# Graph layer and routed experts on one core: earlier weight loads, one-pass words, reordered expert products, zero products in five waits

## The diff under test

The first two weight blocks of both layers, which were loaded once all adjacency blocks had been issued, are loaded in halves behind the adjacency blocks of windows 10 to 17, and the split biases are stored in window 6. The words come from six float32r products of 54 columns and a few VectorE instructions that pack them, where they were 28 float32 products. VectorE splits the first weight block in one place, ahead of its wait for the token list, and the second one before the first row tile. A layer's products run as four hi.hi, then four lo.hi, then four hi.lo, each group behind its own wait. TensorE multiplies a zero tile of 512 columns into unused banks 9, 3, 5, 8, 2 and 14 times in the waits between the stages.

```diff
+FIELD = 5
+NO_WORD = sum((E - 1) << FIELD * i for i in range(5))
+BIAS_OUT_IN, WEIGHTS_IN = 6, 10
...
-    put("word_of", np.concatenate([(mine - (E - 1)) * E ** i + starts * (i < 4) * 2 ** (20 + i) for i in range(5)], 1))
-    put("begin_of", (p % PAGES == 0)[:, None] * np.array([1, 2]))
+    put("word_of", np.concatenate([mine - (E - 1) + E * starts, mine - (E - 1),
+                                   (p % PAGES == 0)[:, None] * np.ones((1, 2))], 1))
...
+            def store_biases():
+                sp.wait_ge(bias_ok, 1)
+                for n in range(2):
+                    for h, half in enumerate((bias_hi, bias_lo)):
+                        sp.dma_start(bias_dram[n, :, h, :], half[32 * n:32 * n + E, :].bitcast(F32)).then_inc(bias_out, 16)
+            def first_weights(i):
+                n, e, h = i // 2 % 2, i // 4, i % 2
+                if not h:
+                    if e:
+                        sp.wait_ge(raw_in[n], e * 48)
+                    load_bias(n, e, slice(e * D, (e + 1) * D))
+                load_half(n, h, slice(e * P, (e + 1) * P), e)
             for n in range(2, STEPS + WINDOWS):
                 sp.wait_ge(adj_lo_ok, n - 1)
                 load_adj(n)
-                if n == STEPS + 14:
+                w = n - STEPS
+                if w == BIAS_OUT_IN:
+                    store_biases()
+                if w == WEIGHTS_IN:
+                    sp.wait_ge(bias_out, 64)
+                    sp.wait_ge(bias_zero, 2)
+                if WEIGHTS_IN <= w < WEIGHTS_IN + 8:
+                    first_weights(w - WEIGHTS_IN)
+                if w == 14:
                     give_gates(0)
-                if n == STEPS + 20:
+                if w == 20:
                     give_gates(1)
-            give_gates(2)
-            w_dram = (w1, w2)
-            HALF = C * D // 2
-            def load_layer(n, e, at, par, ring):
-                sp.dma_start(bias_row[n][0:2, ring].bitcast(F32), bias_dram[n, e]).then_inc(raw_in[n], 16)
-                for h in range(2):
-                    sp.dma_start(w_raw[:, n, par, h * HALF:(h + 1) * HALF],
-                                 w_dram[n][at, h * HALF:(h + 1) * HALF]).then_inc(raw_in[n], 16)
-            def load_static(n, e):
-                if e >= 1:
-                    sp.wait_ge(raw_in[n], e * 48)
-                if e >= 2:
-                    sp.wait_ge(split_lo[n], e - 1)
-                load_layer(n, e, slice(e * P, (e + 1) * P), e % 2, slice(e % 4 * D, (e % 4 + 1) * D))
-            sp.wait_ge(bias_ok, 1)
-            for n in range(2):
-                for h, half in enumerate((bias_hi, bias_lo)):
-                    sp.dma_start(bias_dram[n, :, h, :], half[32 * n:32 * n + E, :].bitcast(F32)).then_inc(bias_out, 16)
-            sp.wait_ge(bias_out, 64)
-            sp.wait_ge(bias_zero, 2)
-            for n, e in ((0, 0), (1, 0), (0, 1), (1, 1)):
-                load_static(n, e)
-            give_gates(3)
-            give_gates(4)
+            for b in range(2, 5):
+                give_gates(b)
...
+            pool.memset(idle_r[:, :].bitcast(F32), 0.0).then_inc(rounded, 1)
...
-            split_piece(0, 0, 0, 1)
...
             ins.then_inc(sel_ok, 1)
+            for piece in range(C):
+                split_piece(0, 0, piece, 1)
             dve.wait_ge(compact_mm, 1)
...
             dve.wait_ge(words_mm, 1)
-            dve.tensor_scalar(begins[:, :], words_ps[:, SLOTS // 2:SLOTS], 0.0, None, ALU.add)
-            dve.tensor_scalar(plan[:, :], words_ps[:, 0:SLOTS // 2], float(NO_WORD), None, ALU.add).then_inc(table_ok, 1)
-            for piece in range(1, C):
-                split_piece(0, 0, piece, 1)
+            link(dve.tensor_scalar(fields[:, :], words_ps, 0.0, None, ALU.add))
+            def field(kind, i):
+                at = kind * TAB + i
+                return fields[:, at:at + SLOTS].rearrange("p (n two) -> p n two", two=2)[:, :, 0]
+            dve.scalar_tensor_tensor(begins[:, :], field(2, 1), 2.0, field(2, 0), ALU.mult, ALU.add)
+            link(dve.scalar_tensor_tensor(words_f[:, :], field(1, 4), 2.0 ** FIELD, field(0, 3), ALU.mult, ALU.add))
+            for i in (2, 1, 0):
+                link(dve.scalar_tensor_tensor(words_f[:, :], words_f[:, :], 2.0 ** FIELD, field(0, i), ALU.mult, ALU.add))
+            dve.tensor_scalar(plan[:, :], words_f[:, :], float(NO_WORD), None, ALU.add).then_inc(table_ok, 1)
+            split(0, 1, 2)
...
             slot_x_lo(0, 0)
-            split(0, 1, 2)
             slot_x_lo(1, 1)
...
+            def keep_warm(bank, n):
+                for _ in range(n):
+                    pe.matmul(ps[:, bank, :], tri_r[:, :], idle_r[:, :], start=True, stop=True)
+            pe.wait_ge(rounded, 2)
...
             rank(3)
+            pe.wait_ge(acc_read, T - 1)
+            keep_warm(4, 9)
             finish_t(T - 1)
+            keep_warm(4, 3)
             router(T - 1)
             table(2)
             table(3)
+            keep_warm(4, 5)
             rank(4)
+            keep_warm(4, 8)
             pe.wait_ge(tab_rows_ok, 1)
             pe.wait_ge(acc_read, T)
             pe.wait_ge(xn_t_ok, T)
             last_table()
+            pe.wait_ge(logits_ok, T - 1)
+            keep_warm(0, 2)
             pe.wait_ge(tab_ok, 1)
             pe.wait_ge(sel_ok, 1)
             for h in range(2):
-                ins = pe.matmul(compact_ps, tab_sb[:, h, :], sel[:, h, :], start=h == 0, stop=h == 1)
+                ins = pe.matmul(compact_ps, tab_sb[:, h, :], sel[:, h, :].bitcast(F32), start=h == 0, stop=h == 1)
             ins.then_inc(compact_mm, 1)
-            PAIRS = SLOTS // 2
-            for at, name, count in ((0, "word_of", 5), (PAIRS, "begin_of", 2)):
-                for i in range(count):
-                    for h in range(2):
-                        col = 2 * i + h if name == "word_of" else i
-                        ins = pe.matmul(words_ps[:, at:at + PAIRS], const(name)[:, col:col + 1].to_broadcast([P, P]),
-                                        sel[:, h, i:i + 2 * PAIRS].rearrange("p (n two) -> p n two", two=2)[:, :, 0],
-                                        start=i == 0 and h == 0, stop=i == count - 1 and h == 1)
+            for kind in range(3):
+                for h in range(2):
+                    col = 2 * kind + h
+                    ins = pe.matmul(words_ps[:, kind * TAB:(kind + 1) * TAB], word_r[:, col:col + 1].to_broadcast([P, P]),
+                                    sel[:, h, :], start=h == 0, stop=h == 1)
             ins.then_inc(words_mm, 1)
...
-            def layer(dst, n, par, e, act_hi, act_lo, done):
+            def layer(dst, n, s, par, e, act_hi, act_lo, lo_ok, done):
+                at = [bass.ds((e & 1) * (C * D) + c * D, D) for c in range(C)]
+                pe.wait_ge(split_hi[n], e + 1)
                 pe.matmul(dst, two_rows[:, :], bias_row[n][:, bass.ds((e & 3) * D, D)], start=True, stop=False)
                 for c in range(C):
-                    at = bass.ds((e & 1) * (C * D) + c * D, D)
-                    pe.matmul(dst, act_hi[:, par, c * P:(c + 1) * P], w_hi[:, n, at], start=False, stop=False)
-                    pe.matmul(dst, act_lo[:, par, c * P:(c + 1) * P], w_hi[:, n, at], start=False, stop=False)
-                    ins = pe.matmul(dst, act_hi[:, par, c * P:(c + 1) * P], w_lo[:, n, at], start=False, stop=c == C - 1)
+                    pe.matmul(dst, act_hi[:, par, c * P:(c + 1) * P], w_hi[:, n, at[c]], start=False, stop=False)
+                pe.wait_ge(lo_ok, s + 1)
+                for c in range(C):
+                    pe.matmul(dst, act_lo[:, par, c * P:(c + 1) * P], w_hi[:, n, at[c]], start=False, stop=False)
+                pe.wait_ge(split_lo[n], e + 1)
+                for c in range(C):
+                    ins = pe.matmul(dst, act_hi[:, par, c * P:(c + 1) * P], w_lo[:, n, at[c]], start=False, stop=c == C - 1)
                 ins.then_inc(done, 1)
             def layer_1(s, par, e):
-                pe.wait_ge(x_lo_ok, s + 1)
-                pe.wait_ge(split_lo[0], e + 1)
-                layer(h_ps(par), 0, par, e, xt_hi, xt_lo, mm1)
+                pe.wait_ge(x_hi_ok, s + 1)
+                layer(h_ps(par), 0, s, par, e, xt_hi, xt_lo, x_lo_ok, mm1)
             def layer_2(s, par, e):
-                pe.wait_ge(g_lo_ok, s + 1)
-                pe.wait_ge(split_lo[1], e + 1)
+                pe.wait_ge(g_hi_ok, s + 1)
                 pe.wait_ge(y_ok, s + 1)
-                layer(y_ps(par), 1, par, e, gt_hi, gt_lo, mm2)
+                layer(y_ps(par), 1, s, par, e, gt_hi, gt_lo, g_lo_ok, mm2)
...
             pe.wait_ge(tok_ok, 1)
+            keep_warm(0, 14)
             rows_t(0, 0, 16)
             rows_t(1, 1, 16)
             layer_1(0, 0, 0)
```

More of the change, by code:

```diff
@@ L82 @@
 DENSE_BEHIND = {8: 0, 11: 1, 14: 2}
-NO_WORD = sum((E - 1) * E ** i for i in range(5))
+FIELD = 5
+NO_WORD = sum((E - 1) << FIELD * i for i in range(5))
+BIAS_OUT_IN, WEIGHTS_IN = 6, 10
 LN_EPS = 1e-5
```

(43 more changed lines are left out.)

## The program it belongs to

```python
# x: 2048 x 512, adj: 2048 x 2048
x = x + gnn(layernorm(x), adj)      # support = relu(quant(x) @ quant(weight)), quantized; adj @ support, scaled
xn = layernorm(x)
logits = xn @ Wr + br               # 16 experts
topk_w, topk_idx = top_k(softmax(logits), 2); topk_w /= sum(topk_w)
h = gelu(layernorm(xn @ W1[e] + b1[e]) * g1[e] + be1[e])
x = x + sum over the two chosen experts of topk_w * (h @ W2[e] + b2[e])
```

## Baseline

| what | value |
|---|---|
| median of 3 runs | 562.18 us (562.1 to 565.27) |
| profiled execution, its own time | 563.38 us |
| span of its trace | 561.6 us |
| PE (TensorE) busy | 499.5 us, 89% |
| DVE (VectorE) busy | 352.4 us, 63% |
| ACT (ScalarE) busy | 290.8 us, 52% |
| POOL (GpSimd) busy | 234.3 us, 42% |
| granted TensorE clock, 190 to 210 us | 1.00 |
| 210 to 215 us | 0.62 |
| 215 to 245 us | 0.50 |
| 384 to 388, 388 to 392 us | 0.66, 0.50 |
| 428 to 432, 432 to 436 us | 0.71, 0.86 |
| DMA, 120 to 135 and 135 to 150 us | 144 and 177 GB/s, busy share 0.45 and 0.52 |
| DMA, 210 to 215 us | 358 GB/s, busy share 0.99 |

### Profiler output for the unedited kernel

How to read it: one execution, slowest core, us unless ns; L and a number is a source line. 1 busy time by engine, 2 the same in 40 slices (tenths; PEclk the granted TensorE clock), 3 DMA queues, 4 the chain that set the end, 5 groups by cost and what they waited for, 6 DMA issues and landing times.

```text
span 561.6 us, 10545 instructions
## 1 busy us (share of the span) xinstructions
PE 499.5 (89%) x2384; PEld 405.3 (72%) x2385; DVE 352.4 (63%) x703; ACT 290.8 (52%) x488; POOL 234.3 (42%) x303
## 2 busy tenths in 40 slices
PE   1789999999999984788999999997997999999991
PEld 1568887788777763766887788886876888778881
DVE  5797855646667584477566667666766856666440
ACT  2664644434243413326567666765866766664440
POOL 5584502321625352244344444443434454444441
PEclk9999999999999995579999999997998999999996
DMA  8522215555444528138657776778498676534442
GB/s 303 198 76 75 84 50 193 198 168 188 130 174 152 187 77 312 41 125 286 164 126 194 187 203 154 180 195 216 123 299 213 158 218 152 146 60 78 77 81 46
DMA packets 33192, 88.29 MB, mean 157 GB/s; under 512 B 6064, under 2 KB 6208, under 8 KB 33040
## 3 DMA queue, kind: packets, MB, share of 16 engines
q1 hardware_dynamic: 18912, 56.53, 30.7%
q0 software_dynamic: 9648, 23.09, 20.9%
q10 hardware_dynamic: 4608, 8.39, 3.9%
HBM read 68.60 MB, written 19.40 MB: 157 GB/s over the span
## 4 chain that ended last, share of the span: by engine, by line
PE 51%; DVE 18%; ACT 8%; issue 7%; POOL 6%; DMA 4%; DVEq 2%; ACTq 1%; SPq 1%; POOLq 0%
PE ps L1407 10%; PE ps L1406 10%; PE ps L1408 10%; PE ps L1253 5%; PE ps L1240 4%; DVE w_lo L1172 3%; PE ps L1403 3%; PE ps L1426 3%; ACT w_hi L803 2%; POOL rstd L555 2%; DMA w_raw<-in_w 2%; DVE adj_lo L922 2%; ACT adj_hi L671 2%; PE ps L1398 2%; ACT xn L700 2%
## 5 line engine op out<-in xcount | busy, mean ns | idle before, releaser
L830 ACT ACTIVATE g_sb<-ps,be_sb,g_sb 128x128 f32<-128x128 f32 x160 | 60.1, 458 | 78.9 <-PE ps L1426 78.9
L598 POOL DMA_INDIRECT xg<-xn_rows,tok_i x45 | 49.9, 1110 | 105.2 <-ACT gate L809 66.3
L1172 DVE TENSOR_TENSOR w_lo<-w_raw,w_hi x58 | 68.5, 1222 | 28.1 <-ACT w_hi L803 19.5
L1270 PE MATMUL ps<-sup,adj_hi 128*128 128x512 f32 x192 | 78.3, 408 | 2.3 <-DVE adj_lo L922 2.3
L1270 PE MATMUL ps<-sup,adj_lo 128*128 128x512 f32 x192 | 75.3, 392 | 0.0
L631 POOL DMA_INDIRECT out<-y_sb,scat_i x39 | 64.3, 1649 | 16.3 <-issue 11.7
L1408 PE MATMUL ps<-w_lo,xt_hi 128*128 (+1 forms) x168 | 68.7, 409 | 0.0
L1407 PE MATMUL ps<-w_hi,xt_lo 128*128 (+1 forms) x168 | 68.6, 408 | 0.0
L1406 PE MATMUL ps<-w_hi,xt_hi 128*128 (+1 forms) x168 | 68.6, 408 | 0.0
L922 DVE SCALAR_TENSOR_TENSOR adj_lo<-adj_raw,small,adj_hi 128x1024 fp32r<-128x1024 f32 x32 | 40.7, 1273 | 39.6 <-ACT adj_hi L671 39.5
L1407 PE MATMUL ps<-w_hi,gt_lo 128*128 (+1 forms) x160 | 63.9, 399 | 0.0
(11 more groups left out here) (172 smaller groups left out, 1001.7 us busy)
## 6 DMA issues: line engine op xcount, KB each, us to landing
w_raw<-in_w SPq DMA_DIRECT2D x64, 512.0 KB
adj_raw<-in_adj_steps SPq DMA_DIRECT2D x32, 512.0 KB, 3.5
out<-x_sb ACTq DMA_DIRECT2D x16, 256.0 KB, 3.0
xn_rows<-xn ACTq DMA_DIRECT2D x16, 256.0 KB, 2.9
x_sb<-in_x SPq DMA_DIRECT2D x3, 1024.0 KB, 12.6
gw_raw<-in_gnn_w SPq DMA_DIRECT2D x1, 1024.0 KB, 5.1
x_sb<-in_x SPq DMA_DIRECT2D x2, 512.0 KB, 7.1
xg<-xn_rows,tok_i POOLq DMA_INDIRECT x45
```

Source lines behind the costliest of these rows:

```text
L598: return pool.indirect_dma_start(xg[:, s % 2, :], None, xn_rows, bass.IndirectOffsetOnAxis(ap=tok_i[:, s:s + 1], axis=0)).then_inc(gathere ...
L830: ins = act.activation(g_sb[:, par, c * P:(c + 1) * P], ht_ps(par)[:, c * P:(c + 1) * P], ACT.Gelu, scale=g1_sb[:, bass.ds(e_s * C + c, 1) ...
L1172: ins = dve.tensor_tensor(w_lo[:, n, at], w_raw[:, n, :, :].rearrange("p a n -> p (a n)")[:, at], w_hi[:, n, at].bitcast(F32), ALU.subtract)
L1270: ins = pe.matmul(acc_bank(t), part[:, n % 2, k * P:(k + 1) * P], sup[:, first_k + k, :], start=first_k + k == 0 and part is adj_hi, stop= ...
```

## Timing with the edit

| | before | changed |
|---|---|---|
| median | 562.99 us (4 runs, 562.1 to 565.27) | 550.2 us (4 runs, 549.26 to 550.45) |
| profiled execution, its own time; span | 563.38; 561.6 us | 550.24; 548.4 us |
| PE busy; DVE; ACT; POOL | 499.5; 352.4; 290.8; 234.3 us | 498.4; 353.4; 291.3; 233.0 us |
| last graph router starts (R) | 206.48 us | 208.31 us |
| second expert layer to run starts | 246.71 us, R + 40.2 | 237.34 us, R + 29.0 |

A forecast was written before the change was run, and what follows sets the result against it. TensorE was taken to wait on other engines in the transition, at half clock from 215 us, and to bound the expert stage apart from weight-change waits; 562.2 - 11.8 - 7.0 + 0.5 gave about 544 us, range 537.5 to 551.

The forecast's parts named there:

- Early weights: Transition: ScalarE's first split no longer holds xn_t's copy, about 3.8 us less; second split no longer holds the table copy, some 5 us.
- VectorE's hit values: Transition, last router: with the weights there, these are the next limit, ending at 213.8 us; about 3.8 us less.
- the forecast's two terms: Transition: about 3.8 us from the earlier last router, some 5 us from the wait ahead of the table transposes.
- The transition as a whole: From the last graph matmul to the expert stage: in all 11 to 12 us come off.
- Words: Transition: 28 products of 6.13 us become six under 1 us, but the first gather hangs on the token list.
- Zero products: Waits between the stages: they fit into idle time; no separate gain or cost was given.
- the steps around it at full clock: Transition, around the 4.13 us wait ahead of the table transposes: with that wait gone, some 5 us.
- Ordered products: Expert stage, two waits for w_lo: 4 us each, less 1 us given back to waits for h_hat, so 7 us.
- Cost of the loads: Eight graph-stage windows: half a megabyte more each, DMA load from about 165 to 305 GB/s, costing 0.5 us.
- the sum: Whole kernel: 562.2 - 11.8 - 7.0 + 0.5, about 544 us.

## Looking back

### Why the time lay inside the forecast's range, and where its sum was off

The main cause of the 12.8 us is the early loading of the first weight blocks: alone on the kernel before it made it 6.8 us faster (556.62 us against 563.4). The second is the order of a layer's products: taking it back made the changed kernel 3.9 us slower (554.11 against 550.2). The 2 us left over go to the one-pass words and what the parts do to each other; the runs don't separate them. The zero products brought nothing in the total: without them the kernel took 549.56 us. The parts don't simply add up: taken out of the changed kernel, the early loads cost only 3.0 us in the total (553.24 us), though the second expert layer then started 7.3 us later. The expert stage took 3.4 us less there: no wait in it up to 540 us was followed by half clock, and in the changed kernel's trace two were, each worth about 1.7 us by the granted clock.

- Early weights. The forecast said that ScalarE's two splits wait for weights and hold the copy of xn_t and then the copy of the table, some 3.8 and 5 us. Right: the last router moved from 9.25 to 5.12 us behind the last graph router (the router products right behind the last adjacency product), and the wait ahead of the table transposes went. VectorE's hit values were the next limit, as named: it read the last logits only behind them, at 215.58 us, 1.1 us after the router had ended. The product of the table with the selection of slots starts 8.6 us earlier after the last graph router, where the forecast's two terms make 8.8 us; 7.3 us of this stand in the kernel with the early weights alone, at half clock, so the clock's part is 1.3 us at most.
- The transition as a whole. The forecast said 11 to 12 us; the second expert layer started 11.2 us earlier, counted from the last graph router. Of these, 7.2 us come with the early weights alone. Some 2 us were in no term of the forecast, and that its size fits is luck to that extent: the third gather is used 3.9 us after its issue where it was 6.0 us before, and in all eight traces it takes the longer time where the load of the third weight block is issued with it or ahead of it, and the shorter where the gather is 0.9 us or more ahead; no run tried this on purpose. What ran against it was not foreseen either: the split that was moved ahead of the row tile ran on VectorE beside the second gather and stretched its issue from 0.98 to 2.80 us; with the split put back the first layer started 1.6 us earlier, but the third gather then met the load, and nothing was left of it from the last graph router to the end (0.5 us longer).
- Words. The forecast said that the first gather hangs on the token list and not on the words, so that their 5.3 us would not show in full. Half right: with the old words put back, TensorE reached the row transposes late, with the 14 zero products behind the words, and the second layer started 4.6 us later (2.7 us of it a wait for the third gather, which met the load), but the run from the last graph router to the end was only 2.6 us longer, and the median 1.7 us.
- Zero products. The forecast had them in idle time, free, and counted on "the steps around it at full clock". They cost next to nothing (the first row transposes started 0.4 us later after the gather's issue, ahead of a longer wait), and the clock held at 1.00 up to 225 us. But the steps there wait for other engines: without the products, at half clock, the first gather was issued 0.6 us later. The second layer started 3.2 us later, 1.8 us of it the third gather's landing, and all of that was gone at the end. Of the 3.3 us given back, 1.3 us is a wait for h_hat that the later start filled, and the rest is the clock: after 244 us no wait up to 520 us was followed by half clock in that run, and in the changed kernel two were.
- Ordered products. This is the step that missed its size. The forecast counted 4 us for each of two waits for w_lo, 2.1 us of the wait and about 2 to 2.5 us of the half clock behind it, less 1 us: 7.0 us. Measured: 3.8 us between the traces, 3.9 us by taking the order back. The waits did shrink, from 5.9 to 1.7 us, 2.1 us each as forecast. But 2.1 us came back, not 1: the waits for h_hat grew from 7.4 to 8.1 us, and 1.4 us of idle time came up ahead of one group of h_hat transposes. The profile names no engine for it; VectorE had that h_hat ready by 415.87 us. And the half clock went behind one of the two waits only, which leaves 1.7 us of the 3.8 for it. The forecast took the two for alike, but they were not before the change either: the clock was 0.66 and 0.50 in the 8 us at the first, 0.71 and 0.86 in the 8 us at the second. TensorE's timeline at the second of the waits before:

```profile
428.27 0.49 PE L1403 MATMUL ps<-bias_row,two_rows 128*128 x1 [2.98 <-DVE w_lo L1172]
```

  and both waits in the changed kernel, with the slow products behind the second:

```profile
377.00 1.18 PE L1458 MATMUL ps<-w_lo,xt_hi 128*128 x4 [0.93 <-DVE w_lo L1209]
...
414.67 1.17 PE L1458 MATMUL ps<-w_lo,xt_hi 128*128 x4 [0.77 <-DVE w_lo L1209]
417.29 1.09 PE L1474 MATMUL ps<-k_sb,h_hat 128*128 128x128 f32 x4 [1.45 <-issue]
...
418.61 1.91 PE L1452 MATMUL ps<-w_hi,gt_hi 128*128 x4
```

  Two shorter waits in a row, 0.77 and 1.45 us, were followed by the lower clock (0.67 over 416 to 420 us), where before one wait of near 3 us was. Behind the wait at 377.00 us the clock stayed at 1.00. A wait for h_hat early in the stage (2.20 us before, 1.82 us near 255 us here) kept its half clock as well.
- Cost of the loads. The forecast said 0.5 us, from a DMA load of 305 GB/s. The load rose less, from 177 to 272 GB/s over 135 to 150 us (busy share 0.52 to 0.82): the eight loads were issued 4.9 us apart, and half a megabyte in that time is some 108 GB/s, not 140. The stage grew by 0.2 us, so the adjacency blocks were not held up.
- The result stands at 550.2 us, 6 us above the forecast of 544 and just inside the end of its range at 551. Against the sum, the ordered products gave 3.2 us less, the transition 0.6 us less, up to 1.6 us is a lower clock at 32 to 36 us in the graph stage, long before the first early load (chance is likely, but not shown), and 0.8 us is that the sum started from 562.2 us where the median of before came to 563.0. The times of the kernel before spread with the clock too: 560.4 us at a mean of 0.960, 564.71 us at 0.947.

### What to carry to other kernels

Look for an engine that waits for a transfer in program order ahead of small work that others need: there the whole wait, and not the small work, is the price, and an earlier issue of the transfer gets it back (7.2 us here for 0.2 us of load). Where a stage waits for other engines, a faster TensorE clock is worth little in it (0.6 us up to the first gather here, and nothing in the total); leave the filler products out once before trusting them. When a variant moves a stage by some us, measure from a common point in the trace, since the clock behind later waits can give back 3 us or take them.

### What the hardware did that was not expected

GpSimd's issue of a gather took 0.98 us alone and 2.80 us (2.90 us in another run) while VectorE ran a subtraction of two SBUF tensors to SBUF (2.28 us), and its rows were used 5.2 us after the issue where they were used after 3.6 us with the split elsewhere. A gather whose issue began 0.13 us ahead of the same subtraction (228.52 against 228.65 us, without the zero products) took 0.98 us as well. The Trainium skill, "SBUF — State Buffer", section "Who interferes with whom", says that a VectorE instruction with two SBUF inputs contends with a GpSimd instruction that reads SBUF; the trace agrees. The same section infers that such a `tensor_tensor` leaves the writing of descriptors alone; here the issue of an indirect gather, whose offsets lie in SBUF, was held, so for that form the measurement decides.

Waits of equal length were not followed by the same clock. In the changed kernel TensorE waited 1.82 us for h_hat at 255.57 us, and the four hi.hi products behind it took 1.73 us; without the zero products it waited 1.84 us at the same place of the program, and they took 1.08 us:

```profile
255.57 0.66 PE L1474 MATMUL ps<-k_sb,h_hat 128*128 128x128 f32 x4 [1.82 <-DVE h_hat L1216]
...
256.50 1.73 PE L1452 MATMUL ps<-w_hi,gt_hi 128*128 x4
```

```profile
258.14 0.66 PE L1469 MATMUL ps<-k_sb,h_hat 128*128 128x128 f32 x4 [1.84 <-DVE h_hat L1216]
...
259.17 1.08 PE L1447 MATMUL ps<-w_hi,gt_hi 128*128 x4
```

The granted clock was 0.69 over 255 to 260 us in the first and 1.00 in the second. Stretches held at one level show 1.00 or 0.50, which is 2.4 and 1.2 GHz. The Trainium skill, "TensorE: Matmul & The Clock Gate", section "What's actually happening", names the same two levels. What decides between them behind a wait of this length was not tried.
